# Query and key rows of a two-layer attention and expert kernel: three stored parts instead of six, whole-sequence row buffers, x1 written over x

## What was changed

Three parts are stored per kind instead of six copies. Each kind's rows are read in three loads of a whole sequence, which repeat the parts, in runs of 512 elements. The ring has two buffers of a sequence each instead of three of two tiles. Within a row the tile and head index is now the innermost (token-major form) or the outermost (head-major form) of 16. The loads of the experts' gates are issued some slots later. x1 is written over x, and the normalised rows of layer 1 with their token number go to a tile xk of their own.

```diff
-RING = 3
-PAIR = 2 * P
+RING = 2
+RTL = 4
+RTX = RTL * P
+BY_HEAD, BY_TOKEN = "p (q x s) -> p q x s", "p (q s x) -> p q x s"
...
-        x_all = sb("x_all", [P, TILES, D + 1])
-        x1_all = sb("x1_all", [P, TILES, D])
+        x_all = sb("x_all", [P, TILES, D])
...
-        QT = sb("QT", [P, RING, NJ * PAIR], BF16)
-        KT = sb("KT", [P, RING, NJ * PAIR], BF16)
+        QT = sb("QT", [P, RING, NJ * RTX], BF16)
+        KT = sb("KT", [P, RING, NJ * RTX], BF16)
...
-        qk_dram = nc.dram_tensor("qk_scratch", (2, 4, NROW // HD, P, S), BF16).ap()
+        qk_dram = nc.dram_tensor("qk_scratch", (2, 4, 3, P, S), BF16).ap()
...
             def store_rows(K, kind):
-                side = kind % 2
                 sp.wait_ge(split_step, 14 * K + (4, 11, 7, 14)[kind])
-                of = (parts, parts2)[kind // 2][:, side]
-                for at, a, b in (((0, 0, 3), (3, 0, 2), (5, 0, 1)), ((0, 0, 3), (3, 1, 3), (5, 2, 3)))[side]:
-                    sp.dma_start(qk_dram[K % 2, kind, at:at + b - a].rearrange("n p s -> p n s"),
-                                 of[:, a:b, :]).then_inc(rows_stored[kind], 16)
...
+                sp.dma_start(qk_dram[K % 2, kind].rearrange("n p s -> p n s"),
+                             (parts, parts2)[kind // 2][:, kind % 2, :, :]).then_inc(rows_stored[kind], 16)
+
+            def load_rows(n, kind):
+                K, x0 = n * RTL // TPB, RTX * (n % (TPB // RTL))
+                if n >= RING:
+                    sp.wait_ge(ex_psum, NU * RTL * (n - RING + 1))
+                sp.wait_ge(rows_stored[kind], 16 * (K + 1))
+                m, base = (QT, KT)[kind % 2], HALF * (kind // 2)
+                for at, a, b in (((0, 0, 3), (3, 0, 2), (5, 0, 1)), ((0, 0, 3), (3, 1, 3), (5, 2, 3)))[kind % 2]:
+                    r0 = base + HD * at
+                    sp.dma_start(ring(m, r0, r0 + HD * (b - a), n),
+                                 qk_dram[K % 2, kind, a:b].rearrange("n (d j) s -> (n d) j s", d=HD)[:, :, x0:x0 + RTX])\
+                        .then_inc(rows_loaded[kind][n % RING], 16)
...
                 if 0 <= k + 1 < B:
-                    if l == 29:
-                        store_rows(k + 1, 0)
-                    if l == 34:
-                        store_rows(k + 1, 2)
-                    if l == 37:
-                        top_queries(2 * k + 2)
-                        bottom_queries(2 * k + 2)
-                    if l == 40:
-                        store_rows(k + 1, 1)
-                    if l == 43:
-                        top_keys(2 * k + 2)
-                    if l == 45:
-                        store_rows(k + 1, 3)
-                    if l == 49:
-                        bottom_keys(2 * k + 2)
-                    if l == 59:
-                        top_queries(2 * k + 3)
-                        top_keys(2 * k + 3)
-                        bottom_queries(2 * k + 3)
-                        bottom_keys(2 * k + 3)
+                    for kind, stored, loaded in ((0, 29, 33), (2, 35, 38), (1, 41, 43), (3, 46, 49)):
+                        if l == stored:
+                            store_rows(k + 1, kind)
+                        if l == loaded:
+                            load_rows(TPB // RTL * (k + 1), kind)
+                    if RTL < TPB and l == 59:
+                        for kind in range(4):
+                            load_rows(TPB // RTL * (k + 1) + 1, kind)
...
-                woven_to, woven_of = (("p (t h s) -> p t h s", "p (t s h) -> p t h s"),
-                                      ("p (t s h) -> p t h s", "p (t h s) -> p t h s"))[side]
-                pool.tensor_copy(parts2[:, side, part, :].rearrange(woven_to, t=TPB, h=NH),
-                                 parts[:, side, part, :].rearrange(woven_of, t=TPB, h=NH)).then_inc(split_step, 1)
+                to_form, of_form = ((BY_HEAD, BY_TOKEN), (BY_TOKEN, BY_HEAD))[side]
+                pool.tensor_copy(parts2[:, side, part, :].rearrange(to_form, q=TPB // RTL, s=BLK),
+                                 parts[:, side, part, :].rearrange(of_form, q=TPB // RTL, s=BLK)).then_inc(split_step, 1)
...
-            def head(m, r0, r1, t, h):
-                return woven(m, r0, r1, t // 2 % RING, t % 2).rearrange("p j (s h) -> p (j s) h", h=NH)[:, :, h]
+            def fixed(m, r0, r1, t, h, c):
+                x = NH * (t % RTL) + h
+                return m[r0:r1, t // RTL % RING, :].rearrange("p (js x) -> p js x", x=NH * RTL)[:, P * c:P * c + P, x]
+
+            def moving(m, r0, r1, t, h):
+                x0 = P * (t % RTL) + BLK * h
+                return ring(m, r0, r1, t // RTL)[:, :, x0:x0 + BLK]
...
-                pe.matmul(MX[n % 2][:, :], head(QT, 0, NROW, t, h)[:, P * c:P * c + P],
-                          plain(KT, 0, NROW, t // 2 % RING)[:, :, x0:x0 + BLK],
+                pe.matmul(MX[n % 2][:, :], fixed(QT, 0, NROW, t, h, c), moving(KT, 0, NROW, t, h),
                           start=True, stop=True).then_inc(mx_psum, 1)
...
-                pe.matmul(EX[n % 2][:, :], head(KT, HALF, AROW, t, h)[:, P * c:P * c + P],
-                          plain(QT, HALF, AROW, t // 2 % RING)[:, :, x0:x0 + BLK],
+                pe.matmul(EX[n % 2][:, :], fixed(KT, HALF, AROW, t, h, c), moving(QT, HALF, AROW, t, h),
                           start=True, stop=True).then_inc(ex_psum, 1)
...
                         if side == 0:
-                            to = to.rearrange("p (t s h) -> p t h s", t=TPB, h=NH)
-                            of = of.rearrange("p (t h s) -> p t h s", t=TPB, h=NH)
+                            to = to.rearrange(BY_TOKEN, q=TPB // RTL, s=BLK)
+                            of = of.rearrange(BY_HEAD, q=TPB // RTL, s=BLK)
...
-                if nxt and l in (52, 54, 57):
-                    gates_in(k + 1, (52, 54, 57).index(l))
+                if nxt and l in (55, 57, 61):
+                    gates_in(k + 1, (55, 57, 61).index(l))
...
-                    dve.tensor_tensor(x1_all[:, rows, :], MS[:, :].rearrange("p (c d) -> p c d", d=D),
-                                      x_all[:, rows, 0:D], ALU.add).then_inc(ms_emptied, 1)
+                    dve.tensor_tensor(x_all[:, rows, :], MS[:, :].rearrange("p (c d) -> p c d", d=D),
+                                      x_all[:, rows, :], ALU.add).then_inc(ms_emptied, 1)
```

More of the change, by code:

```diff
@@ L182, in build @@
         row_to = sb("row_to", [P, TILES], U32)
+        xk = sb("xk", [P, TILES, D + 1])
         Tt0 = sb("Tt0", [P, CG, P])
@@ L294, in build @@
         valsT_ready = sem("valsT_ready")
-        top_loaded = [sem(f"top_loaded{n}") for n in range(2 * RING)]
-        keys_loaded = [sem(f"keys_loaded{n}") for n in range(RING)]
+        rows_loaded = [[sem(f"rows_loaded{kind}{r}") for r in range(RING)] for kind in range(4)]
         rows_stored = [sem(f"rows_stored{n}") for n in range(4)]
-        bottom_loaded = [sem(f"bottom_loaded{n}") for n in range(RING)]
         gate_loaded = [sem(f"gate_loaded{n}") for n in range(3)]
@@ L397, in build, with ring @@
                 MS_ORDER["nm", TPB * k + l // NU - 1] = len(MS_ORDER)
[L399 to L403, removed]
+        def ring(m, r0, r1, n):
+            return m[r0:r1, n % RING, :].rearrange("p (j x) -> p j x", j=NJ)
         def filled(what, n):
@@ L460, in _ @@
             xv = d["x"].rearrange("(t p) d -> p t d", p=P)
-            sp.dma_start(x_all[:, 0:TPB, 0:D], xv[:, 0:TPB, :]).then_inc(s_x0, 16)
+            sp.dma_start(x_all[:, 0:TPB, :], xv[:, 0:TPB, :]).then_inc(s_x0, 16)
             for to, of in W0_LOADS:
@@ L464, in _ @@
             for a, b in ((4, 12), (12, 22), (22, 32)):
-                sp.dma_start(x_all[:, a:b, 0:D], xv[:, a:b, :]).then_inc(s_x, 16)
+                sp.dma_start(x_all[:, a:b, :], xv[:, a:b, :]).then_inc(s_x, 16)
             sp.wait_ge(rows_set, 1)
@@ L476, in store_rows @@
             def store_rows(K, kind):
-                side = kind % 2
                 sp.wait_ge(split_step, 14 * K + (4, 11, 7, 14)[kind])
-                of = (parts, parts2)[kind // 2][:, side]
-                for at, a, b in (((0, 0, 3), (3, 0, 2), (5, 0, 1)), ((0, 0, 3), (3, 1, 3), (5, 2, 3)))[side]:
-                    sp.dma_start(qk_dram[K % 2, kind, at:at + b - a].rearrange("n p s -> p n s"),
-                                 of[:, a:b, :]).then_inc(rows_stored[kind], 16)
-            def spread(K, kind):
-                sp.wait_ge(rows_stored[kind], 3 * 16 * (K + 1))
-                return qk_dram[K % 2, kind].rearrange("n (d j) s -> (n d) j s", d=HD)
@@ L522, in _ @@
                     for h in range(NH):
-                        x0 = P * (t % 2) + BLK * h
-                        sp.dma_start(plain(QT, NMROW, AROW, t // 2 % RING)[:, :, x0:x0 + BLK],
+                        x0 = P * (t % RTL) + BLK * h
+                        sp.dma_start(ring(QT, NMROW, AROW, t // RTL)[:, :, x0:x0 + BLK],
                                      nmT[12 * h:12 * h + 12, :]).then_inc(nm_rows, 16)
                 if 0 <= k + 1 < B:
```

(74 more changed lines are left out.)

## The program it belongs to

```python
def _L0_attn_ref(x, Wqkv, bqkv, Wo, bo):
    B, S, D = x.shape; H = 16; hd = D // H
    qkv = (x @ Wqkv.T + bqkv).reshape(B, H, S, 3 * hd)
    q, k, v = jnp.split(qkv, 3, axis=-1)
    scores = jnp.einsum('bhsd,bhtd->bhst', q, k) * (1.0 / math.sqrt(hd))
    attn = jax.nn.softmax(scores, axis=-1)
    vals = jnp.einsum('bhst,bhtd->bhsd', attn, v)
    return vals.reshape(B, S, D) @ Wo.T + bo
...
x = x + _L0_attn_ref(xn, ...) * _silu(_L0_ffn_ref(xn, ...))     # x1
xn = _layernorm(x, axis=-1)
x = x + _L1_attn_ref(xn, ...) * _silu(_L1_ffn_ref(xn, ...))
```

## The kernel as it stood

| | before |
|---|---|
| median of 3 runs, us | 1109.96 |
| lowest and highest, us | 1105.51, 1121.73 |
| profiled execution, its time and its span, us | 1110.22, 1108.4 |
| mean granted TensorE clock | 0.876 |
| TensorE matmul, weight load, busy | 74%, 36% |
| VectorE, ScalarE, GpSimd busy | 60%, 49%, 50% |
| DMA packets, and MB | 198893, 135.45 |
| packets under 512 B | 73353 |

### Profiler output for the unedited kernel

One profiled execution on the slowest core, in us unless ns is written; L12 is line 12 of the kernel. 1 busy time (PEld: TensorE's weight loads), 2 busy tenths in 40 slices (PEclk: granted clock), 3 DMA queues, 4 the chain that ended last, 5 costly groups with the idle time before them and its releaser, 6 DMA issues.

```text
span 1108.4 us, 18410 instructions
## 1 busy us (share of the span) xinstructions
PE 817.0 (74%) x6570; PEld 399.5 (36%) x6570; DVE 669.8 (60%) x1245; ACT 538.8 (49%) x1043; POOL 549.1 (50%) x661
## 2 busy tenths in 40 slices
PE   1288698698796996987986986574487556888891
PEld 1032132132232322321321321462255344777681
DVE  5656466466565664664674771558989835343337
ACT  1216455465463563654653666343365453666452
POOL 2749257356375573583592522286346762212222
PEclk9999699699898797896996999586789967999996
DMA  6697937838838659469269300100000387787332
GB/s 191 158 196 170 164 83 197 128 106 199 122 133 187 85 152 192 79 171 172 79 169 166 88 30 1 10 1 1 1 0 0 87 228 199 204 253 209 106 93 76
DMA packets 198893, 135.45 MB, mean 122 GB/s; under 512 B 73353, under 2 KB 185890, under 8 KB 198690
## 3 DMA queue, kind: packets, MB, share of 16 engines
q1 hardware_dynamic: 187298, 96.45, 40.8%
q10 hardware_dynamic: 9472, 33.82, 10.6%
q0 software_dynamic: 2048, 4.21, 1.0%
HBM read 97.79 MB, written 36.27 MB: 121 GB/s over the span
## 4 chain that ended last, share of the span: by engine, by line
PE 42%; DVE 18%; issue 14%; POOL 13%; DMA 9%; ACT 4%; SPq 1%; DVEq 0%; ACTq 0%; POOLq 0%
PE AV L981 9%; PE MX L943 8%; DMA Tt<-k_scratch 4%; PE FF L971 4%; DVE nmax L1628 3%; POOL xg L751 3%; DMA gate_scratch<-gT 3%; POOL xs_scratch L899 3%; PE MX L1230 2%; DVE U L1852 2%; PE MX L1129 1%; POOL parts L721 1%; PE MX L1292 1%; PE MB L990 1%; PE MA L1222 1%
## 5 line engine op out<-in xcount | busy, mean ns | idle before, releaser
L1628 DVE TENSOR_REDUCE nmax<-MX 128x1 f32<-128x512 f32 x512 | 334.6, 683 | 231.1 <-PE MX L943 229.5
L1344 ACT ACTIVATE E<-EX 128x512 f32<-128x512 f32 x512 | 289.4, 598 | 260.0 <-PE EX L956 243.2
L956 PE MATMUL EX<-QT,KT 51*128 51x512 bf16 x512 | 190.7, 421 | 62.5 <-issue 46.1
L943 PE MATMUL MX<-KT,QT 48*128 48x512 bf16 x512 | 193.5, 423 | 51.2 <-DVE nmax L1628 27.7
L751 POOL TENSOR_TENSOR xg<-xg,xnT 128x512 f32<-128x512 f32 x128 | 162.2, 1276 | 13.3 <-DMA xg<-gate_scratch 13.3
L981 PE MATMUL AV<-E,vp 128*32 128x512 f32 x1024 | 148.8, 655 | 1.0 <-ACT E L1344 1.0
L971 PE MATMUL FF<-xg,w_r 64*128 64x512 f32 x256 | 134.0, 603 | 7.5 <-POOL xg L751 6.7
L972 PE MATMUL MA<-xg,w_r 64*128 64x512 f32 x256 | 134.5, 605 | 0.0
L943 PEld LDWEIGHTS MX<-KT,QT 48*128 48x128 bf16 x512 | 48.4, 114 | 218.7 <-DVE nmax L1628 144.9
L782 POOL TENSOR_TENSOR vals<-OT,rden 128x128 f32<-128x128 f32 x32 | 13.1, 409 | 212.3 <-DVE rden L1636 212.3
L915 POOL DMA_INDIRECT moe_scratch<-route_buf,row_to x32 | 31.2, 974 | 111.9 <-DVE route_buf L1922 104.6
(11 more groups left out here) (287 smaller groups left out, 1468.1 us busy)
## 6 DMA issues: line engine op xcount, KB each, us to landing
xg<-gate_scratch ACTq DMA_DIRECT2D x64, 512.0 KB, 4.5
Tt<-k_scratch SPq DMA_DIRECT2D x16, 1024.0 KB, 8.7
qk_scratch<-parts SPq DMA_DIRECT2D x32, 384.0 KB, 4.8
qk_scratch<-parts SPq DMA_DIRECT2D x32, 256.0 KB, 4.8
eab<-ea_scratch SPq DMA_DIRECT2D x16, 512.0 KB
QT<-qk_scratch SPq DMA_DIRECT2D x32, 192.0 KB, 5.4
QT<-qk_scratch SPq DMA_DIRECT2D x16, 384.0 KB, 7.7
KT<-qk_scratch SPq DMA_DIRECT2D x16, 384.0 KB, 6.7
```

Source lines behind the costliest of these rows:

```text
L943: pe.matmul(MX[n % 2][:, :], head(QT, 0, NROW, t, h)[:, P * c:P * c + P], plain(KT, 0, NROW, t // 2 % RING)[:, :, x0:x0 + BLK], start=True ...
L956: pe.matmul(EX[n % 2][:, :], head(KT, HALF, AROW, t, h)[:, P * c:P * c + P], plain(QT, HALF, AROW, t // 2 % RING)[:, :, x0:x0 + BLK], star ...
L1344: act.activation(E[:, a % 2, h, :], EX[n % 2][:, :], ACT.Exp, scale=float(HD) ** -0.5).then_inc(e_ready, 1)
L1628: dve.tensor_reduce(nmax[t % 2][:, :, :].rearrange("p h c -> p (h c)")[:, u:u + 1], MX[G % 2][:, :], AX.X, ALU.max, negate=True).then_inc( ...
```

## Measured

The edit cost 10.5% of the run time.

| | before | after |
|---|---|---|
| median, us (4 runs each) | 1114.66 | 1235.68 |
| lowest and highest, us | 1105.51, 1121.73 | 1221.65, 1241.11 |
| span of the profiled execution, us | 1108.4 | 1236.2 |
| mean granted TensorE clock | 0.876 | 0.839 |
| DMA packets, and MB | 198893, 135.45 | 113004, 122.86 |

The kernel is slower by 10.5%: the ratio is 1.1049, with a 95% interval of 1.09 to 1.1198. One run of the kernel after, at 1241.11 us, fell in a slower state; the ratio compares the means of the other runs, and the two medians alone would give 1.1086. The loss is in layer 0. From the last EX to the end the two kernels take 422.6 and 427.5 us.

A forecast was written before the change was run, and what follows sets the result against it. TensorE's in-order queue was taken to set the pace, held by one small maxima transfer, not bulk bandwidth. 1110 - 33 - 5 + 10 = 1082, taken as 1078 us since an eighth stall may shrink too; range 1045 to 1118.

The forecast's parts named there:

- The place: Attention loop: TensorE stands once per sequence at a tile's first exponent product, awaiting maxima behind a bulk load; 46.1 us over eight times.
- Longer reorders on GpSimd: Reorders on GpSimd get longer but lie beside the path; no cost was counted.
- although the load doubles to 768 KB, about 2 us off its landing: Row load ahead of the maxima: lands about 2 us sooner, with half as many pieces and no gate loads beside it.
- 1.5 us off that of the store: Row-set store in SyncE's queue: halving the stores takes about 1.5 us off its landing.
- its single issue: Row-set store on SyncE: one issue for three, about 1.4 us off the issue.
- The 33 us: Wait before the exponent products: 5 us of each 5.6 us stall saved over seven sequences, some 33 of 46.1 us.
- The row for a load of 192 KB in pieces of 256 B: Key load ahead of the maxima: its short pieces take 8.6 us to land, and the maxima ride behind it.
- The 1 KB runs: Row loads: they move in 1 KB pieces, half as many pieces as before.
- The products after the stall: TensorE products right after the stall: 0.58 us instead of 0.41; another 5 us may come back.
- The weights: Weight loads exposed after the row maximum, 206 waits: the 32-byte step costs some 50 ns more each, 10 us lost.
- The other side: Double load lands as late as before, stall stays, 1024 weight loads cost 50 ns or more: about 1150 us; slower 0.11.

## Looking back

### Why the prediction was wrong

The prediction was 1078 us, faster by 3%; measured were 1235.68 us, slower by 10.5%.

**The main cause.** SyncE's queue carries, in order, the loads of the rows, the stores of the next rows, and four small loads of maxima without which TensorE can't go on. SyncE also waits for each store to land before it issues the load that reads it. The change doubled what a load moves, to 768 KB: the second half of a sequence's rows, which had been issued behind the maxima, now stands ahead of them, and ahead of the stores. A store landed in 9.4 us instead of 4.8, SyncE waited 227 us for its stores where it had waited 80, and TensorE idled for 143.6 us ahead of the exponent products where it had been 46.1. With half of each load's columns left out from the third sequence on (in pieces of 512 B instead of 16 KB), and all else kept, the store landed in 5.0 us, the idle time was 54.5 us and the time 1142.41 us. With all bytes kept and the row loads moved behind the maxima, the idle time was 15.7 us and the time 1157.92 us. Those two ways to the same wait bring back 93 and 78 of the 121 us.

The spans of the two profiled executions differ by 127.8 us: 19.8 ahead of the first score block, 103.1 in the loop from there to the last one, of which this wait is 97.5, and 4.9 behind it.

**The place was right.** The prediction said that TensorE stands once per sequence for the maxima, because they ride behind a bulk load. The kernels that keep the order of the queue bear this out, for their time follows that wait: 1142 us at 54.5, 1215 at 125.3, 1236 at 143.6, 1269 at 175.8, 1328 at 229.9. The kernel with the maxima ahead is off this line, 1158 us at 15.7, since it waits for keys and gates instead. Longer reorders on GpSimd were said to lie beside the path, and SyncE waited only 2.4 us for them.

**The step that failed: "although the load doubles to 768 KB, about 2 us off its landing", and 1.5 us off that of the store.** It counted pieces and left bytes out, and it took the store alone. The store did get its single issue, 0.39 us instead of 2.11. But it stood behind the doubled load in the queue, and landed 4.6 us later than before, not 1.5 earlier. The doubled load itself gained nothing either: the four loads of the sequence around 305 us were through 8.6 to 12.6 us after their issue, and the profile of the kernel with one load per row set has 8.4 to 8.6 us to landing for 768 KB. The 33 us that were to be gained at the wait turned into 97.5 us of loss. The row for a load of 192 KB in pieces of 256 B, 8.6 us to landing, had been read as the cost of its pieces; it was measured with other loads and stores in the same queue, so it was not the price of that load alone.

**A second thing was missed: three loads for one.** The rows of each set are loaded to 24, 16 and 8 partitions by three DMAs, since the parts are repeated. With six copies stored and pieces of 1 KB, one load to 48 partitions took 1215.01 us where three loads took 1327.88. The halved stores were bought with this. Yet one load per row set was still 8.9% slower than the kernel before, so the three loads are not the main cause.

**The 1 KB runs.** The prediction counted on pieces of 1 KB. They did not come about: the pieces were of 16 KB. Forced to 1 KB the kernel took 1269.31 us, so the large pieces did not make the loss.

**The products after the stall.** The prediction took back 5 us, since products right after a stall took 0.58 us instead of 0.41. With longer stalls this went the other way. The granted clock was 0.84 in the loop (90 to 750 us) where it had been 0.89 (90 to 650 us), and the products of exponents and values, which the change leaves alone, took 701 ns on average instead of 655, 11 us more in all.

**The weights.** The prediction priced the step of 32 bytes instead of 8 at 10 us, on the weight load alone. A weight load grew from 109 to 141 ns at the median. The product behind it grew as well, from 402 to 432 ns, which the prediction did not have. With pieces of 1 KB, and read at the step of 8 bytes, the score products were busy for 18 us less, and the kernel took 1265.62 us against 1269.31, a difference inside the intervals. What the step costs in a kernel that does not wait for its maxima was not measured.

**The other side.** The worst case named was a double load that lands as late as before, at 1150 us; its own terms, 1110 and 50 ns on each of 1024 weight loads, give 1161. The load could hold the store and the maxima back longer, and twice per sequence; that case was left out, and so the time fell outside the range.

**What stays open.** The half-column kernel is still 21 us behind the kernel before, and its first score block is as late as that of the kernel after, at 73.1 us instead of 52.7. For the kernel after the trace takes these 20 us apart. VectorE first fills one strip of the row buffers, which are larger now, and the first load of keys comes a longer turn later (before, then after):

```profile
4.77 10.30 DVE L1588 MEMSET KT<- 32x12288 bf16 x1 [2.62 <-issue]
...
33.60 3.86 SPq L481 DMA_DIRECT2D qk_scratch<-parts  x6
...
47.76 0.54 SPq L498 DMA_DIRECT2D KT<-qk_scratch  x1
```

```profile
5.62 13.71 DVE L1560 MEMSET KT<- 32x16384 bf16 x1 [3.47 <-issue]
...
37.81 0.38 SPq L475 DMA_DIRECT2D qk_scratch<-parts  x1
...
62.23 1.07 SPq L486 DMA_DIRECT2D KT<-qk_scratch  x3
```

The first store is 4.2 us later, of which the longer filling is 3.4; from it to the first load of keys it takes 24.4 us instead of 14.2, and from there to the first score block 10.3 instead of 4.9. No run takes one of these away. Open too is why three narrow loads are slower than one, beyond their issue.

### What to carry to other kernels

A queue that one engine fills in order is priced by what stands ahead of the smallest transfer that anyone waits for, bytes above all here, and not by its total: total bytes fell by 9%, packets by 43%, and the kernel lost 10.5%. Before a load is made larger or earlier, list what is issued behind it and who waits for that, the issuing engine's own waits among it. Saving a store by repeating it in several narrow loads can cost more than the store: with pieces of 1 KB, half of the stores and three loads took 1269.31 us, all of the stores and one load 1215.01.

### What the runs showed of the hardware

- Two contiguous sides merge: rows of 1 KB that follow one another in DRAM and in the target went as single pieces of 16 KB. With 32 unused elements behind each row they went as 1 KB pieces, and three issues took 2.17 us instead of 1.05.
- A store's time to landing is that of its queue: a store of 384 KB landed in 4.8 us in the kernel before, and in the later kernels in 5.0 us behind loads of 384 KB, 9.4 behind loads of 768 KB and 10.1 behind the same loads in pieces of 1 KB.
- A weight load of 128 bf16 columns took 109 to 110 ns at a step of 8 bytes and 141 ns at a step of 32, and the product of 512 columns behind it 402 to 403 and 432 ns (all medians). The Trainium skill, "SBUF — State Buffer", "Door 1: The DMA port swizzle", says that accesses which go to a new line of 16 bytes each time pay a penalty. The two weight loads agree with it.
- A GpSimd copy of 512 bf16 elements between the two orders took 1009 ns on average with a smallest step of 8 bytes and 1807 ns with 32. Apart, the copies that read at the step went from 670 to 1112 ns, and those that write at it from 1348 to 2502. The Trainium skill, "GPSIMD Engine Reference", "Performance pitfalls for Q7 kernels", has a row for reads at a step above 8 bytes, half as much again per element; the copies that read at the step are 66% longer here, and those that write at it 86%, and the measured numbers count.
